# Sixteen-head cross attention: one exponential per score bank, keys split on GpSimd, and another order of jobs

### What is the reference?

```python
def _L1_xattn_ref(x_q, x_k, x_v, W_Q, b_Q, W_K, b_K, W_V, b_V, W_O, b_O):
    B, L, _ = x_q.shape          # 32, 64
    S = x_k.shape[1]             # 1601
    H, dk = (N_HEADS, D_K)       # 16, 8
    Q = (x_q @ W_Q + b_Q).reshape(B, L, H, dk).transpose(0, 2, 1, 3)
    K = (x_k @ W_K + b_K).reshape(B, S, H, dk).transpose(0, 2, 1, 3)
    V = (x_v @ W_V + b_V).reshape(B, S, H, dk).transpose(0, 2, 1, 3)
    scores = jnp.einsum('bhld,bhsd->bhls', Q, K) / jnp.sqrt(jnp.float32(dk))
    attn = jax.nn.softmax(scores, axis=-1)
    ctx = jnp.einsum('bhls,bhsd->bhld', attn, V)
    ctx = ctx.transpose(0, 2, 1, 3).reshape(B, L, H * dk)
    return ctx @ W_O + b_O
```

### What does the change do?

For the sixteen-head attention alone: each score bank gets an exponential of its own, and the next unit's scores wait for the first of the two only. A product waits for both. ACT writes the keys in fp32 to a ring of three chunks in an unused part of QW; GpSimd casts a chunk to the high part and subtracts it for the low part. DVE has no part in the keys any more. In that attention GpSimd computes the low part of a context at M8 rather than at the head of an item. The order string is another one.

```diff
-    16: ("M0 K0 H0 K1 H1 S0 M1 P-1 K2 H2 K3 H3 S1 V0 M2 S2 V1 M3 S3 M4 P0 M5 S4 M6 P1 M7 S5 P2 P3 M8 S6 M9 P4 P5 S7 "
-         "M10 M11 P6 S8 M12 P7 M13 S9 V2 M14 S10 M15 P8 P9 S11 P10 V3 R0 S12 P11 "),
+    16: ("M0 P-1 K0 K1 S0 H0 M1 K2 V0 M2 S1 K3 V1 M3 S2 P0 M4 S3 M5 H1 P1 S4 M6 P2 M7 H2 S5 P3 M8 S6 M9 "
+         "P4 S7 H3 M10 P5 P6 M11 S8 M12 P7 S9 V2 M13 S10 P8 M14 S11 M15 P9 V3 S12 P10 P11 R0 "),
...
+        self.parts = 2 if self.halved else 1
...
-        return {"K": ["act", "dve"], "V": ["act"], ...
+        return {"K": ["act"] if self.halved else ["act", "dve"], "V": ["act"], ...
...
+            KF = QW[:, 3:8, :].rearrange("p a n -> p (a n)").bitcast(F32)
+            def keys_full(b, j):
+                return KF[:, (4 * b + j) % 3 * 402:(4 * b + j) % 3 * 402 + att.kchunks[j][1]]
+            def keys_split(b, j):
+                return (sem("keys_split"), 4 * b + j + 1) if att.halved else emptied((b, "K", j), "dve")
+            def score_bank(b, x, i):
+                return ps[:, (2 * unit(b, x) + i) % att.score_banks, :]
+            def scored(b, x, parts):
+                return exps, units + att.parts * unit(b, x) + parts
...
             def pe_scores(b, x):
-                emptied_exp = unit(b, x) - (1 if att.score_banks == 3 else 2)
-                if emptied_exp >= 0:
-                    eng.wait_ge(exps, units + emptied_exp + 1)
+                if unit(b, x):
+                    if att.halved:
+                        eng.wait_ge(*scored(b, x - 1, 1))
+                    elif unit(b, x) > 1:
+                        eng.wait_ge(*scored(b, x - 2, 1))
...
             def pe_product(b, x):
-                eng.wait_ge(exps, units + unit(b, x) + 1)
+                eng.wait_ge(*scored(b, x, att.parts))
...
             def act_exp(b, x):
-                nc.scalar.activation(Pb[0:n, buffer(b, x), 0:banks * 512].rearrange("p (a c) -> p a c", a=banks),
-                                     score_banks(b, x)[0:n, 0:banks, :], ACT.Exp, scale=att.scale).then_inc(exps, 1)
+                if att.halved:
+                    for i in range(2):
+                        nc.scalar.activation(Pb[0:n, buffer(b, x), i * 512:(i + 1) * 512], score_bank(b, x, i)[0:n, :],
+                                             ACT.Exp, scale=att.scale).then_inc(exps, 1)
...
             def act_keys(b, j):
+                if att.halved and 4 * b + j >= 3:
+                    eng.wait_ge(sem("keys_split"), 4 * b + j - 2)
                 eng.wait_ge(*filled_with(job))
-                nc.scalar.activation(keys(b)[:, 0, c0:c0 + n], work(job)[:, 0:n], ACT.Identity, bias=bias(f"bk{t[-1]}")
+                out = keys_full(b, j) if att.halved else keys(b)[:, 0, c0:c0 + n]
+                nc.scalar.activation(out, work(job)[:, 0:n], ACT.Identity, bias=bias(f"bk{t[-1]}")
...
+            def pool_keys(b, j):
+                c0, n = att.kchunks[j]
+                high, low = (keys(b)[:, part, c0:c0 + n] for part in range(2))
+                if j == 0 and b >= 2:
+                    for p in range(2):
+                        eng.wait_ge(*kst_landed(b - 2, p))
+                eng.wait_ge(*emptied((b, "K", j), "act"))
+                nc.gpsimd.tensor_copy(high, keys_full(b, j)).then_inc(sem("keys_high"), 1)
+                eng.wait_ge(sem("keys_high"), 4 * b + j + 1)
+                nc.gpsimd.tensor_tensor(low, keys_full(b, j), high, ALU.subtract).then_inc(sem("keys_split"), 1)
...
             def sp_stack(b):
-                eng.wait_ge(*emptied((b, "K", 3), "dve"))
+                eng.wait_ge(*keys_split(b, 3))
...
             if role == "pool":
                 pool_context_low(0)
                 pool_context_low(1)
+                if att.halved:
+                    for j in range(4):
+                        pool_keys(1, j)
...
                 for b in range(B):
-                    if b + 3 < B:
+                    if b + 3 < B and not att.halved:
                         pool_context_low(b + 3)
                     for kind, j in att.order:
+                        if kind == "K" and b + 2 < B and att.halved:
+                            pool_keys(b + 2, j)
+                        if kind == "M" and j == 8 and b + 3 < B and att.halved:
+                            pool_context_low(b + 3)
```

More of the change, by code:

```diff
@@ L139, in emptied_by @@
     def emptied_by(self, job):
-        return {"K": ["act", "dve"], "V": ["act"], "M": ["dve"], "R": ["act", "dve"] if self.halved else ["act"]}[job[1]]
+        return {"K": ["act"] if self.halved else ["act", "dve"], "V": ["act"], "M": ["dve"], "R": ["act", "dve"] if self.halved else ["act"]}[job[1]]
     def banks(self, job):
@@ L575, in pe_scores @@
                         eng.wait_ge(*emptied((b, "R", 0), by))
-                emptied_exp = unit(b, x) - (1 if att.score_banks == 3 else 2)
-                if emptied_exp >= 0:
-                    eng.wait_ge(exps, units + emptied_exp + 1)
-                out = score_banks(b, x)
+                if unit(b, x):
[3 more added lines that the diff above has]
+                        eng.wait_ge(*scored(b, x - 2, 1))
                 for ti, tile in enumerate(att.exps[x]):
@@ L584, in pe_scores @@
                             for h in range(2):
-                                mm = nc.tensor.matmul(out[0:n, h, g * 128:(g + 1) * 128], KST[half[h], b % 3, g, k0:k0 + n],
+                                mm = nc.tensor.matmul(score_bank(b, x, h)[0:n, g * 128:(g + 1) * 128], KST[half[h], b % 3, g, k0:k0 + n],
                                                       QW[half[h], b % 3, g * 128:(g + 1) * 128], start=True, stop=True,
@@ L588, in pe_scores @@
                         else:
-                            mm = nc.tensor.matmul(out[0:n, ti, g * 128:(g + 1) * 128], KST[0:ROWS, b % 3, g, k0:k0 + n],
+                            mm = nc.tensor.matmul(score_bank(b, x, ti)[0:n, g * 128:(g + 1) * 128], KST[0:ROWS, b % 3, g, k0:k0 + n],
                                                   QW[0:ROWS, b % 3, g * 128:(g + 1) * 128], start=True, stop=True)
@@ L635, in act_exp @@
                 eng.wait_ge(scores, units + unit(b, x) + 1)
-                nc.scalar.activation(Pb[0:n, buffer(b, x), 0:banks * 512].rearrange("p (a c) -> p a c", a=banks),
-                                     score_banks(b, x)[0:n, 0:banks, :], ACT.Exp, scale=att.scale).then_inc(exps, 1)
+                if att.halved:
+                    for i in range(2):
+                        nc.scalar.activation(Pb[0:n, buffer(b, x), i * 512:(i + 1) * 512], score_bank(b, x, i)[0:n, :],
+                                             ACT.Exp, scale=att.scale).then_inc(exps, 1)
+                else:
+                    nc.scalar.activation(Pb[0:n, buffer(b, x), 0:banks * 512].rearrange("p (a c) -> p a c", a=banks),
+                                         score_banks(b, x)[0:n, 0:banks, :], ACT.Exp, scale=att.scale).then_inc(exps, 1)
             def act_keys(b, j):
@@ L641, in act_keys @@
                 c0, n = att.kchunks[j]
-                if j == 0 and b >= 2:
+                if j == 0 and b >= 2 and not att.halved:
                     for p in range(2):
                         eng.wait_ge(*kst_landed(b - 2, p))
+                if att.halved and 4 * b + j >= 3:
+                    eng.wait_ge(sem("keys_split"), 4 * b + j - 2)
                 eng.wait_ge(*filled_with(job))
-                nc.scalar.activation(keys(b)[:, 0, c0:c0 + n], work(job)[:, 0:n], ACT.Identity, bias=bias(f"bk{t[-1]}")
+                out = keys_full(b, j) if att.halved else keys(b)[:, 0, c0:c0 + n]
+                nc.scalar.activation(out, work(job)[:, 0:n], ACT.Identity, bias=bias(f"bk{t[-1]}")
                                      ).then_inc(freed["act"], 1)
@@ L784, in cross_attention @@
                         act_keys(0, j)
-                    if role == "dve":
+                    if role == "dve" and not att.halved:
                         dve_keys_low(0, j)
+                    if role == "pool" and att.halved:
+                        pool_keys(0, j)
                 if role == "sp":
                     sp_stack(0)
-                return emptied((0, "K", 3), "dve")
+                return keys_split(0, 3)
             if role == "pe":
@@ L846, in cross_attention @@
                 nc.vector.tensor_tensor(BV[:, 2:3], ps[:, SUM, 8:9], bias(bname), ALU.add)
-                for j in range(4):
-                    dve_keys_low(1, j)
+                if not att.halved:
+                    for j in range(4):
+                        dve_keys_low(1, j)
                 for j in range(len(att.mjobs)):
@@ L861, in cross_attention @@
                             dve_shift_rows(b + 1)
-                        if kind == "H" and b + 2 < B:
+                        if kind == "H" and b + 2 < B and not att.halved:
                             dve_keys_low(b + 2, j)
```

### What does the profiler show before the change?

The page is one execution under the profiler, slowest core; times in us unless marked ns, Lnnn a source line. Parts: engine busy times, 40 slices in busy tenths (PEclk is TensorE's granted clock), DMA queues, the critical chain, the costliest instruction groups (busy, mean ns, idle before and its releaser), DMA issues. The chain is left out here.

```text
span 1996.8 us, 67986 instructions
## 1 busy us (share of the span) xinstructions
PE 1784.8 (89%) x29656; PEld 1112.0 (56%) x29656; DVE 1389.0 (70%) x2411; ACT 1228.5 (62%) x1789; POOL 506.3 (25%) x399
## 2 busy tenths in 40 slices
PE   7899999999999576998599999999999998857898
PEld 5577777777755454443355555555555555525543
DVE  2577777777636654665688888888888887337565
ACT  3377777777733552332278777877787777338243
POOL 4322323222131511112112222222222220024265
PEclk8799999999999687999799999999999999778999
DMA  4355555555300301654645554555555551030011
GB/s 151 95 139 149 143 150 136 144 147 140 75 2 6 60 3 43 169 146 145 114 73 96 97 94 87 101 94 97 89 101 91 96 92 28 1 65 4 28 37 43
DMA packets 66549, 178.33 MB, mean 89 GB/s; under 512 B 20276, under 2 KB 24500, under 8 KB 65844
## 3 DMA queue, kind: packets, MB, share of 16 engines
q1 hardware_dynamic: 64436, 170.85, 38.9%
q10 hardware_dynamic: 1824, 3.20, 0.8%
HBM read 84.39 MB, written 1.31 MB: 43 GB/s over the span
## 5 line engine op out<-in xcount | busy, mean ns | idle before, releaser
L636 ACT ACTIVATE Pb<-ps 128x1024 f32<-128x1024 f32 (+2 forms) x640 | 630.5, 1001 | 187.2 <-PE ps L585 139.5
L709 DVE TENSOR_REDUCE MX<-ps 128x2 f32<-128x804 f32 (+1 forms) x386 | 369.0, 985 | 51.3 <-PE ps L552 46.6
L605 PE MATMUL ps<-Pb,V 128*17 128x64 f32 (+1 forms) x13312 | 365.2, 249 | 0.2 <-ACT Pb L636 0.2
L605 PEld LDWEIGHTS ps<-Pb,V 128*17 128x17 f32 (+1 forms) x13312 | 251.8, 98 | 83.5 <-issue 69.4
L711 DVE TENSOR_REDUCE MX<-ps 128x1 f32<-128x402 f32 (+1 forms) x512 | 265.6, 568 | 30.2 <-PE ps L556 24.2
L753 POOL TENSOR_TENSOR ABO<-CT 128x1601 bf16<-128x1601 f32 x44 | 125.9, 2863 | 565.6 <-DMA CT<-ctxT 565.6
L552 PE MATMUL ps<-KST,QW 50*128 50x402 bf16 (+1 forms) x1024 | 176.1, 342 | 22.4 <-ACT V L656 11.1
L585 PE MATMUL ps<-QW,KST 50*128 50x128 bf16 (+1 forms) x3328 | 167.1, 220 | 30.9 <-ACT Pb L636 23.9
L585 PEld LDWEIGHTS ps<-QW,KST 50*128 50x128 bf16 (+1 forms) x3328 | 96.4, 96 | 125.6 <-ACT Pb L636 93.1
L656 ACT ACTIVATE V<-ps 128x512 f32<-128x512 f32 (+1 forms) x256 | 130.9, 514 | 40.2 <-PE ps L538 30.2
L556 PE MATMUL ps<-KST,QW 96*128 96x402 bf16 (+1 forms) x512 | 148.4, 339 | 5.5 <-DVE C L695 0.7
(11 more groups left out here) (246 smaller groups left out, 2986.3 us busy)
## 6 DMA issues: line engine op xcount, KB each, us to landing
CT<-ctxT SPq DMA_DIRECT2D x44, 800.5 KB, 4.8
KST<-HL SPq DMA_DIRECT2D x320, 100.1 KB, 2.9
KST<-C SPq DMA_DIRECT2D x320, 100.1 KB, 3.0
Pb<-routed SPq DMA_DIRECT2D x64, 256.0 KB, 4.0
ABO<-ctxT SPq DMA_DIRECT2D x10, 800.5 KB, 5.3
T<-ctxT SPq DMA_DIRECT2D x10, 800.5 KB, 4.5
KST<-HL SPq DMA_DIRECT2D x128, 50.0 KB, 2.7
KST<-C SPq DMA_DIRECT2D x128, 50.0 KB, 2.7
```

The costliest lines, as they stand in the source:

```text
L605: mm = nc.tensor.matmul(ps[32 * quad:32 * quad + m, SUM, oc:oc + nh * S], V[0:n, b % 2, tile, v0:v0 + m], Pb[0:n, buffer(b, x), ti * att.W ...
L636: nc.scalar.activation(Pb[0:n, buffer(b, x), 0:banks * 512].rearrange("p (a c) -> p a c", a=banks), score_banks(b, x)[0:n, 0:banks, :], AC ...
L709: nc.vector.reduce_max(MX[:, b % 2, 2 * j:2 * j + 2], work(job)[:, :, 0:n], AX.X).then_inc(freed["dve"], 1)
```

### How fast was the old version?

| what | value |
|---|---|
| median of 3 runs | 1993.44 us (1987.66 to 1996.09) |
| the profiled execution's own time | 1998.57 us |
| its span in the trace | 1996.8 us |
| mean granted TensorE clock | 0.944 of full |
| busy over the span: PE, DVE, ACT, POOL | 1784.8, 1389.0, 1228.5, 506.3 us |
| DVE key remainders (two groups of 128, both attentions) | 632 ns each |
| ACT exponentials (640, both attentions) | 1001 ns each on the mean |

### Did it help?

The kernel now needs 2.5% less time.

The kernel after takes 1943.00 us (1939.62 to 1946.06), against 1993.31 us before with one more run counted in: a ratio of 0.9751, 95% interval 0.9723 to 0.9778, faster by 50 us. The prediction of 1969 us had the direction and half the size.

What follows compares the result with a forecast made beforehand. The prediction took the sixteen-head attention's loop of exponential and scores as setting the pitch, 22.4 us per item, falling to 21.5 us with the early release. Sum: 1993 - 29 + 5 = 1969 us, range 1943 to 1995 us.

Steps and rivals of the forecast that it cites:

- a pitch (the time per item) that falls to 21.5 us: Sixteen-head attention: time per item falls from 22.4 to 21.5 us, 0.9 us less, times 32 items, 29 us.
- 5 us at the start: GpSimd at the start: item 1's keys now stand before the first queries, adding about 5 us.
- a loop of 1.58 us: Sixteen-head attention: exponential 1.02 us, then scores, 0.50 us until the next exponential; 13 per item, 20.5 us, sets the pitch.
- 15.3 and 5.2 us of ACT: ACT per item: 13 exponentials of about 1.18 us, 15.3 us; key and value evictions, shift rows and output, about 5.2 us.
- The loop no longer leaves ACT idle: Scores start after half the exponential, so the 0.50 us wait lies behind the second half, about 0.59 us.
- ACT's work per item, put at 20.6 us: ACT has 20.6 us of work per item; with PE nearly as full, a pitch of 21.5 us was taken.
- DVE loses the key remainders; it is not the limit, so I count nothing: DVE in the sixteen-head attention: freed of key remainders, but not the limit, so no gain was counted.
- Eight passes at about 0.9 us: GpSimd per item: eight passes of 402 columns, 7 us, beside some 5 us it has; it fits.
- The other side, PE as the real limit at 22.4 us or more: PE's in-order waits keep the pitch at 22.4 or raise it to 22.8 us, about 2010 us; slower by over 0.5%: 0.12.

### Why was the prediction right in direction and half as large as it should be?

The main cause of the 50 us: the loop of scores, exponential, scores was made shorter, and the new order with the keys off DVE let the engines use the room. With the exponential halves and their early release alone the kernel took 1969.18 us, 24 us below the 1993.31 us before. The other 26 us come only when the new order and the keys on GpSimd are both there: 1943.00 us. And all of it needs the release: with everything in place but the scores released after both halves, the kernel took 2055.71 us; with one exponential over both banks, 2034.86 us.

The forecast's sum was 29 us for a pitch (the time per item) that falls to 21.5 us, less 5 us at the start. The pitch fell from 22.27 to 20.62 us, 51 us in all. So the forecast lacked 22 us of pitch, and the 5 us at the start do not show in the difference of these two kernels.

- **What bounds the kernel.** The forecast named a loop of 1.58 us, an exponential of 1.02 us and the wait for the scores, 13 times in an item of 22.4 us. Its text gives that wait as 0.50 us, which counts from the scores' start; the sum of 1.58 needs the 0.56 us that lie between the exponentials. Its 15.3 and 5.2 us of ACT make 20.5 and not 20.6 us, which changes nothing. The naming was right: the pitch was 22.27 us, and when the scores of the kernel after waited for both halves again it rose from 20.62 to 24.04 us.
- **"The loop no longer leaves ACT idle".** Nearly. Where units follow each other directly a turn now takes 1.15 us against 1.094 us of exponentials, so short gaps stay. ACT's listed waits for scores fell from 95.2 to 14.0 of 500 us.
- **What the release is worth.** The forecast took a new pitch of 21.5 us for the whole change. With the halves alone the pitch was 21.57 us and the gain 24 us. The figure fits this part of the change by luck, as the next point shows.
- **ACT's work per item, put at 20.6 us.** Mis-sized, and it is what the pitch of 21.5 us was read from. The forecast took a half at its lone duration of about 0.59 us, 1.18 us a pair; a pair filled 1.094 us, since its halves overlap. That is 1.1 us of the difference; the evictions overlap with their neighbours too. ACT was busy 440.88 of 500 us, which in a pitch of 20.62 us is 18.2 us, so there were 2.4 us of room. With the halves alone ACT was busy 419.43 of 500 us, 18.1 us in a pitch of 21.57 us: its work did not set the pitch there either.
- **"DVE loses the key remainders; it is not the limit, so I count nothing", with nothing for the order either.** This is the step that failed. The observation was true and the conclusion false. DVE's time did not matter: with four idle reductions per item DVE was busy 461.13 of 500 us and the kernel took 1940.14 us. What mattered was that DVE, in order, stood waiting for ACT's eviction of a key chunk while maxima queued behind it. With that wait put on the four idle reductions the kernel took 1971.44 us, as with the key remainders themselves on DVE (1968.32 us). The shared bank that a key chunk holds until DVE has read it is not needed to explain the loss; whether it would cost anything alone was not tried. The key remainders stood right behind their key chunks in that run; whether they cost as much at other places in the new order was not tried either.
- **The order.** The forecast gave it no term. With the keys on GpSimd but the old order the kernel took 1973.53 us, no better than the halves alone. ACT's waits for scores were 72.7 of 500 us with the halves alone and 72.4 with the keys on GpSimd as well, whether DVE carried the keys (432.28 us busy) or not (379.24 us). In the old order the keys on DVE made it wait only 7.8 of 500 us for ACT, in the new one 27.0 us, so in the old order there was little to win by moving them. What holds the old order at a pitch of 21.6 us stays open. PE's maxima waited there for an eviction of values by ACT and for reductions by DVE; which job's place does it was not isolated. The new order and the keys on GpSimd without the early release lost 42 us against the kernel before.
- **GpSimd.** Eight passes at about 0.9 us were forecast; the cast took 0.52 us and the subtraction 0.93 us, 5.8 us per item. It was busy 255.08 of 500 us and, among the long waits, no PE wait for the stacked keys stands. Right that it fits. That it computes the low part of the context at another place was not tried alone.
- **The start, put at 5 us.** About right, though it does not show between before and after, where the first item's output was evicted at 1027.8 and at 1027.5 us. Two runs with the halves and the old order show it, of which one has the keys on DVE and the other has the GpSimd part of the change: from the last transfer of queries to the first exponential it took 27.0 us with the keys on DVE and 31.4 us with the keys on GpSimd. Their pitches were equal, 21.57 and 21.56 us, and their times 1969.18 and 1973.53 us. The trace of the kernel before had 30.9 us there, with the keys on DVE; why it is so long stays open.
- **The other side, PE as the real limit at 22.4 us or more.** It did not come. PE was already in use 94.63 of 100 us and went to 97.14 with 8% more items in the same time and the same granted clock (1.00 in both windows): the busy share had held room.

So the mechanism of the release was right. Half of the gain was in parts for which the sum had no term, and the pitch that it took rested on work of ACT that was put too high.

### What carries over to other kernels?

An engine that is not the limit by its busy time can still cost by where it waits: in a pipeline with in-order engines, ask of each job which other engine it waits for and what queues behind it. Here four DVE jobs of 0.6 us per item cost nothing when they waited for nothing, and 25 to 31 us in all when they waited for ACT. And parts of one change need not add up: the early release was worth 24 us in the old order with the keys on DVE, and over 90 us in the new one with the keys on GpSimd (2034.86 against 1943.00 us), because that combination is slower than the kernel before while the loop is closed. Measure the parts both alone and taken out of the whole.

### What did the runs show of the hardware?

Successive activations overlap. In the kernel after, the two 128x512 exponentials of a pair have a mean of 606 ns each but fill 547 ns each of ACT's time, so that halving a 1.02 us activation costs 0.07 us and not the 0.17 us that two lone durations would give. With the loop closed either way, the kernel with two exponentials per unit took 2055.71 us and the one with a single exponential 2034.86 us: 21 us, or 0.05 us for each of the 416 units.

A small DVE operation with two SBUF inputs stood still while GpSimd worked. The first step of the shift took 171 ns before (8 elements per partition), and 767 ns on the mean after, where the new order puts it beside GpSimd's building of the queries. In each of the 24 items from 1100 to 1600 us of the kernel after it ends 0.02 to 0.03 us behind the GpSimd operation, as here (1317.42 against 1317.39 us):

```profile
1316.35 1.04 POOL L770 TENSOR_TENSOR QW<-QS,HM 114x512 bf16<-114x512 bf16 x1 [7.77 <-PE ps L604]
1316.41 0.19 DVE L744 TENSOR_REDUCE MG<-MX 128x8 f32<-128x32 f32 x1
1316.63 0.79 DVE L751 SCALAR_TENSOR_TENSOR MH<-MG 128x8 bf16<-128x8 f32 x1
1317.45 0.17 DVE L753 SCALAR_TENSOR_TENSOR MH<-MG,MH 128x8 bf16<-128x8 f32 x1
1317.68 0.39 PE L586 MATMUL ps<-WB,MH 128*2 128x128 bf16 x8 [0.41 <-DVE MH L753]
```

The reduction at 1316.41 us, with one input and beside the same GpSimd operation, took 0.19 us as ever; with the old order the slowed step took 172 ns again. The Trainium skill, "GPSIMD Engine Reference", section "Key points", says that GpSimd shares its SBUF interfaces with VectorE and contends with its instructions that have two SBUF inputs; the trace agrees. The shift rows on PE wait for this step, which ends 0.6 us later than before in each item; what that costs in the end was not tried.
